# A ring of twelve slots in place of six for the input of a masked Gram kernel

### What is the reference?

```python
mask = jnp.triu(jnp.ones((F, F), dtype=x.dtype), k=1)
gram = jnp.einsum('bfd,bgd->bfg', x, x)
logit = jnp.einsum('bfg,fg->b', gram, W * mask)
return logit[:, None]
```

### What does the change do?

The ring gets twelve slots. The straight part still covers six groups, and the loops of ScalarE, VectorE and GpSimd go over the other 36 groups in three rounds of twelve, where they were six rounds of six. TensorE and SyncE do the same instructions in the same order; SyncE's wait for a slot looks twelve groups back and not six, and each slot has two semaphores of its own, as before.

```diff
     PIECE = BANK // D
-    RING = 6
+    RING = 12
     PRODS = 3
-    FIRST = RING
+    FIRST = RING // 2
     ROUNDS = (TRIPLES // G - FIRST) // RING
```

### What does the profiler show before the change?

One profiled execution on the slowest core, in us unless ns is written; L12 is line 12 of the kernel. 1 busy time (PEld: TensorE's weight loads), 2 busy tenths in 40 slices (PEclk: granted clock), 3 DMA queues, 4 the chain that ended last, 5 costly groups with the idle time before them and its releaser, 6 DMA issues.

```text
span 167.6 us, 2555 instructions
## 1 busy us (share of the span) xinstructions
PE 157.5 (94%) x376; PEld 62.7 (37%) x376; DVE 127.9 (76%) x136; ACT 118.4 (71%) x767; POOL 50.1 (30%) x55
## 2 busy tenths in 40 slices
PE   7699999999799999999999999999999999999860
PEld 7444444434233343333333334433334333333320
DVE  0068788887678888778888778888878888877792
ACT  3066788867857876677777677788677878668662
POOL 3013223422222343222343222234322234322230
PEclk9999999999999999999999999999999999999997
DMA  4999999999999999999999999999999999999700
GB/s 132 290 290 290 290 291 290 290 290 291 292 272 296 289 292 288 291 288 292 288 290 290 292 286 286 288 291 290 290 290 290 288 290 290 292 291 286 139 0 2
DMA packets 89560, 44.81 MB, mean 267 GB/s; under 512 B 2257, under 2 KB 89553, under 8 KB 89553
## 3 DMA queue, kind: packets, MB, share of 16 engines
q1 hardware_dynamic: 89401, 44.71, 110.8%
q10 hardware_dynamic: 152, 0.02, 0.1%
HBM read 44.71 MB, written 0.01 MB: 267 GB/s over the span
## 4 chain that ended last, share of the span: by engine, by line
issue 59%; POOL 22%; PE 11%; DMA 3%; DVE 2%; POOLq 1%; ACTq 1%; DVEq 0%
POOL products L168 22%; PE y L189 10%; DMA w_lanes<-in_L_rec_W_dram 3%; DVE products L241 1%; POOLq L177 1%; DVE end_products L286 1%; ACTq L317 1%; DVE lane_sums L257 0%; DVE lane_sums L245 0%; POOLq L174 0%; PE end_totals L232 0%; DVE weights L263 0%; DVE end_logits L297 0%; DVE logits L292 0%; DVEq L262 0%
## 5 line engine op out<-in xcount | busy, mean ns | idle before, releaser
L189 PE MATMUL y<-x_ring,weights 120*120 120x512 f32 x336 | 150.6, 607 | 3.5 <-DMA x_ring<-in_r_x_dram 2.1
L304 ACT ACTIVATE products<-products 120x128 f32<-120x128 f32 x378 | 111.2, 295 | 42.4 <-DVE products L241 42.4
L241 DVE TENSOR_TENSOR products<-y,x_ring 120x1024 f32<-120x1024 f32 x84 | 102.9, 1225 | 30.3 <-PE y L189 29.1
L189 PEld LDWEIGHTS y<-x_ring,weights 120*120 120x120 f32 x336 | 55.9, 182 | 93.0 <-issue 46.4
L168 POOL TENSOR_TENSOR products<-products 120x448 f32<-120x448 f32 x42 | 47.7, 1136 | 111.9 <-DVE products L241 111.9
L304 ACT ACTIVATION_READ_ACCUMULATOR products<-products (+1 forms) x378 | 70.6, 187 | 0.0
L245 DVE TENSOR_REDUCE lane_sums<-products 120x448 f32 (+1 forms) x42 | 25.6, 609 | 0.1
L212 PE MATMUL y<-zeros 120*120 120x128 f32 x20 | 4.2, 397 | 1.1 <-DVE zeros L260 1.1
L212 PEld LDWEIGHTS y<-zeros 120*120 120x120 f32 x20 | 4.0, 298 | 1.1 <-DVE zeros L260 1.1
L263 DVE TENSOR_TENSOR weights<-w_lanes,mask 120x120 f32<-120x120 f32 x1 | 0.3, 284 | 5.3 <-DMA w_lanes<-in_L_rec_W_dram 5.3
L206 PEld LDWEIGHTS totals<-batch_ones,lane_sums 120*96 120x96 f32 x12 | 2.0, 163 | 3.1 <-issue 3.1
(11 more groups left out here) (14 smaller groups left out, 2.4 us busy)
## 6 DMA issues: line engine op xcount, KB each, us to landing
x_ring<-in_r_x_dram SPq DMA_DIRECT2D x84, 512.0 KB, 7.3
x_end<-in_r_x_dram SPq DMA_DIRECT2D x2, 240.0 KB, 6.5
x_end<-in_r_x_dram SPq DMA_DIRECT2D x1, 120.0 KB, 4.2
w_lanes<-in_L_rec_W_dram ACTq DMA_DIRECT2D x3, 6.2 KB
x_end<-in_r_x_dram SPq DMA_DIRECT2D x1, 40.0 KB, 4.9
out_dram<-logits SPq DMA_DIRECT2D x1, 6.8 KB
out_dram<-end_logits SPq DMA_DIRECT2D x1, 1.2 KB
out_dram<-end_logits ACTq DMA_DIRECT2D x1, 0.0 KB
```

What stands on the lines that cost most here:

```text
L189: return nc.tensor.matmul(into, weights[:, :], moving, start=True, stop=True)
L241: nc.vector.tensor_tensor(products[:, g % PRODS, a:b, :], y[:, (g * STEPS + k) % BUFS, :, :], x_ring[0:LANES, g % RING, a:b, :], ALU.mult) ...
L304: last = nc.scalar.activation(prods[:, j, :], prods[:, j, :], ACT.Copy, accum_out=lane_sums[:, bass.ds(first_sum + j * apart, 1)])
```

### What were the times without the change?

| what | value |
|---|---|
| time, median of three runs | 169.72 us (169.64 to 170.02) |
| the profiled execution's own time | 169.33 us |
| its span | 167.6 us |
| TensorE matmul busy | 157.5 us (94%) |
| VectorE busy | 127.9 us (76%) |
| ScalarE busy | 118.4 us (71%) |
| GpSimd busy | 50.1 us (30%) |
| DMA, mean over the span | 267 GB/s, 44.81 MB |

### Faster or slower?

The kernel now needs 2.9% more time.

The kernel became slower: 174.67 us (median of 6 runs, 174.05 to 175.26) against 169.79 us for the kernel before beside it (169.29 to 170.21), a ratio of 1.0288 with a 95% interval of 1.0264 to 1.0313. That is 4.9 us. The forecast was 169.5 us, with no measurable change as the likeliest case.

The account below looks back on a forecast made before the run. The prediction took the transfers of x to bound the kernel: 44.71 MB at 290 GB/s, 154 us, stays, the end after the last load is unchanged, and a deeper ring returns perhaps 0.3 us. It gave 169.5 us, range 168.9 to 170.2.

Parts of the forecast that it names:

- the transfers set the pace, at 290 GB/s: Transfers of x: DMA engines busy 9 tenths or more from the second slice, about 290 GB/s, with TensorE following them.
- a deeper ring brings nothing: Ring of x: with twelve slots, loads queue longer and land at the same rate; together perhaps 0.3 us returned.
- The row it was argued from: SyncE's queue: 52.6 us in 35 waits, read as waits for products that free a slot, and not on the path.
- the loops turn three times and not six; what a turn costs is hidden before and after: Engine loops: ScalarE waits 42.4 us for products, so a turn's cost was claimed hidden both before and after.
- 44.71 MB of x at 290 GB/s: Main term of the sum: the whole traffic at that rate takes 154 us, and stays.
- The way to a slower time that the forecast named: Loop turns: doubled bodies wait for instructions beyond three product buffers' cover, some 0.7 us a turn, 171.8 us; slower, chance 0.19.

### Why was the prediction wrong?

The main cause: ScalarE's loop body of twelve groups is read from memory again at each turn, 12 blocks of 8 KB more than before in the whole run, eight of them around the two turns, and behind these reads the transfers of x, which bound the kernel, fall below 290 GB/s; that comes to 4.9 us, or 0.41 us a block on average. With ScalarE's loop alone at twelve groups the kernel took 174.66 us against 169.6, and with that loop alone put back in the changed kernel it took 169.7 us.

- That the transfers set the pace, at 290 GB/s, was right, and it is why the change hurts. After the change TensorE's weight loads and matmuls wait longer for x, 49.6 and 5.3 us where it was 44.8 and 2.1, and VectorE's products still wait for TensorE alone. Of the two it is the matmuls' wait that tells: with ScalarE's loop alone at twelve groups, and the same loss, the matmuls waited 5.1 us and the weight loads only 42.1.
- That a deeper ring brings nothing was right: with the ring of twelve and ScalarE's loop back at six groups the kernel took 169.7 us against 169.6, a ratio of 0.9997 (0.9973 to 1.0021). The row it was argued from was misread. The forecast took the 52.6 us of SyncE's waits for waits for a slot; by the times in the trace each slot had been free for at least 7.8 us when its next load was issued. SyncE issued at the pace of the transfers (1.7 us a load in the median, also for loads ahead of which its program has no wait), with five or six loads ahead of the products.
- The step that failed is "the loops turn three times and not six; what a turn costs is hidden before and after". It priced a turn as a wait of ScalarE and nothing else, and so the sum kept 44.71 MB of x at 290 GB/s as a term that "stays". The bytes stayed; the rate did not: it was 244 to 277 GB/s from 80 to 100 us and 261 to 263 from 120 to 150 us. As a wait, a turn is indeed hidden: with ScalarE made to stand about 6 us in each of six rounds, without more code, the kernel took 170.08 us, no difference. But a turn of the long body is also traffic. The six-group body is about 11 KB by the built program; no turn of it shows as a wait, and between 49.3 and 142.0 us, where its turns lie, no block was read. The twelve-group body is about 22 KB; at each of its two turns ScalarE stood 6.1 us, and four blocks were read in the 22 us around it. The blocks of the whole run went from 4 to 16.
- The averages agree: 4.9 us for 12 more blocks is 0.41 us each in the changed kernel; 5.1 us for 12 more is 0.42 with ScalarE's loop alone changed; 5.4 us for 13 more is 0.42 in a straight program of ScalarE padded to about 124 KB, that takes no turn and has no wait of 6 us. But blocks are not equal: in the changed kernel the stretches behind the two turns lost 2.0 and 2.9 us, 0.5 us a block or more, while one read near 20 us cost nothing (291 GB/s from 20 to 30 us).
- The way to a slower time that the forecast named, longer bodies whose instructions come late, had the right part of the kernel and the wrong path. It went by product buffers running out at three turns (three rounds turn back twice), at 171.8 us; the buffers did not run out, and the time was lost in transfers.

The Trainium skill, page "Runtime: NRT & Kernel Launch", section "Instruction fetch mechanics", says that a taken branch to code outside the pages held forces a fetch before execution can go on. The trace agrees: 6.1 us of standing at each turn of the long body, none at those of the short one. The same section calls the cost of going from one block to the next in a long straight program mostly hidden. Here the measurement decides: the wait was hidden from ScalarE in the straight program, and the kernel still lost 5.4 us.

Why 8 KB cost some 0.4 us on average, when at 290 GB/s they would take 0.03 us, is argued from the rates and not shown. A sixteenth of 290 GB/s is 18.1 GB/s, at which 8 KB take 0.45 us, an estimate close to the 0.41 to 0.44 us that the packets of the eight blocks at the turns took; so one block may take one of the 16 DMA engines for that long. If that engine's share of x then comes later, and SyncE's queue takes only a few loads ahead, the other engines run dry until the late one is done. This is what the rates of the changed kernel from 80 to 82 us look like, in slices of 0.05 us:

```profile
GB/s 317 328 307 307 328 317 317 297 287 287 266 215 277 205 225 113 113 133 154 164 113 133 123 113 102 92 92 51 51 51 41 51 51 113 154 184 236 338 287 276
```

They fall in steps to 41 GB/s, the rate of two or three engines, 3 to 5 us after the blocks at 76.6 and 78.3 us, and then come back above 290. The records don't name the DMA engine of a packet, so that it is one and always the same engine stays open, and so does why some blocks cost nothing and those at the turns more than their packets' time. The Trainium skill, page "DMA: Bandwidth & Descriptors", section "Issuing engines are not separate DMA queues", says that transfers started from different engines run on the same 16 DMA engines and interleave. The drops of x behind the blocks are what one would see if reads of instructions do so too; no record here names the engines.

### What carries over to other kernels?

In a kernel bound by transfers, the program itself is traffic: count the blocks of the instruction queue on the page of the profile, before and after, and don't price them at their bytes over the full rate (0.03 us each here); 12 or 13 more came to 0.41 to 0.42 us each on average, though single ones cost nothing and others more. A longer loop body isn't free because its engine has idle time; keep the body that is read anew short enough that its turns show no blocks, and let other loops have another length, as ScalarE's sums here don't depend on the ring. Before making a ring deeper, subtract the times at which its slots come free from the times at which loads are issued; where a slot had long been free, the wait that the list puts down to its release was something else, here most likely a full queue of transfers.

### What did the runs show of the hardware that was not expected?

- A loop body of about 11 KB on ScalarE turned without blocks and without a wait; one of about 22 KB had, at each turn, a wait of 6.1 us and four blocks of 8 KB in the 22 us around it. Where between the two it begins was not measured.
- Twelve more blocks, 0.1 MB in all or 0.2% of the bytes of x, cost 2.9% of the time; eight of the twelve more blocks came at the two turns, the others on the way.
- In a straight program without a turn and without such a wait of the engine, 13 more blocks cost 0.42 us each on average, as the 12 more of the looped one did; a block read near 20 us cost nothing (291 GB/s from 20 to 30 us).
- A wait of 4.9 to 6.3 us of ScalarE in each of six rounds, behind three product buffers, cost nothing that can be measured (1.0011, 0.9987 to 1.0036).
